# Layered attention and expert kernel: order of the last attention's work, lead of the maxima, stores by batch

### Which function is being tuned?

```python
x = x + L0_xattn(layernorm(x), ctx)       # 16 heads of 8, 512 keys, softmax
x = x + L0_ffn(layernorm(x))              # 16 experts, top 4, and a shared one
x = x + L1_xattn(layernorm(x), ctx)       # linear in x and in the mean of ctx
x = x + L1_ffn(layernorm(x))              # 8 experts, top 1 of 7, and a shared one
x = x + L2_xattn(layernorm(x), ctx)       # 16 heads of 8, causal, 256 keys
x = x + L2_ffn(layernorm(x))              # 8 experts, top 2
x = x + L3_xattn(layernorm(x), ctx, ctx)  # one head of 128, 512 keys
x = x + L3_ffn(layernorm(x))              # 64 experts, top 4
```

### What was edited?

In the last attention ACT makes the second copy of turned probabilities (its own semaphore), keys and values are projected ahead of the weighing, and the turn of x, the query projection and the logits of the next batch stand behind it. In attentions 0 and 2 LAG goes from 3 to 1 (stream a 15 heads ahead), some steps move to other heads, `attn` has two buffers, and a stack's DMA names four heads' keys of a row as one run. x is stored by batch at the end of layer 3's experts; `end_phase` is gone.

```diff
-        attn = sb("attn", [P, TPB, P], F32)
+        attn = sb("attn", [P, 2, TPB, P], F32)
...
         def stacked(stack_of, src, p, g, par):
-            slots_of = src[p, :, 64 * par:64 * par + 64, :].rearrange("s (d j) k -> s d j k", d=D)[:, :, 4 * g:4 * g + 4, :]
-            return stack_of[64 * par:64 * par + QROWS, p, 4 * g:4 * g + 4, :], slots_of
+            n = stack_of.shape[3]
+            slots_of = src[p, :, 64 * par:64 * par + 64, :].rearrange("s (d j) k -> s d (j k)", d=D)[:, :, 4 * g * n:(4 * g + 4) * n]
+            return stack_of[64 * par:64 * par + QROWS, p, 4 * g:4 * g + 4, :].rearrange("r j k -> r (j k)"), slots_of
...
-        LAG = 3
+        LAG = 1
...  (POOL: the split of the maxima)
-                        if h == LAG - 1:
+                        if h == 2:
                             split_max(chain, i, 1)
...
-                        if h == LAG + 7 and i + 1 < B:
+                        if h == 9 and i + 1 < B:
                             split_max(chain, i + 1, 0)
...  (DVE)
-                    reach(dve, turned_o, b)
+                    reach(dve, turned_o, b - 1)
...
-                        if h == 11 and i > 0:
+                        if h == 14 and i > 0:
                             add_to_x(i - 1)
...  (ACT)
-                        if h == LAG + 1:
+                        if h == 4:
                             keep_max(i, 1)
                         if h == 5 and i + 1 < B:
                             keep_v(i + 1)
-                        if h == 9 and i > 0:
+                        if h == 11 and i + 1 < B:
+                            keep_max(i + 1, 0)
+                        if h == 12 and i > 0:
                             keep_o(i - 1)
-                        if h == LAG + 9 and i + 1 < B:
-                            keep_max(i + 1, 0)
...  (PE)
-                        if h == 8:
+                        if h == 9:
                             reach(pe, full_k, 2)
                             reach(pe, bias_kept, 1 if causal else 0)
                             turn_max(0, 0)
...
+                            if h == 1:
+                                reach(pe, x_done, i - 1)
...
-                            if h == LAG + 1:
+                            if h == 4:
                                 reach(pe, full_q, min(i + 3, B))
                                 reach(pe, rows_m, 2 * i + 1)
                                 turn_max(i, 1)
...
-                            if h == 9 and i > 0:
-                                reach(pe, full_v, min(i + 2, B))
-                                reach(pe, rows_m, 2 * i + 2)
+                            if h == 11 and i + 1 < B:
+                                reach(pe, full_v, i + 2)
+                                turn_max(i + 1, 0)
+                            if h == 12 and i > 0:
+                                reach(pe, rows_m, min(2 * i + 3, 2 * B))
                                 turn_o(i - 1)
-                            if h == 10 and i > 0:
+                            if h == 13 and i > 0:
                                 project_o(i - 1)
-                            if h == LAG + 9 and i + 1 < B:
-                                reach(pe, full_v, i + 2)
-                                reach(pe, x_done, i)
-                                turn_max(i + 1, 0)
...  (layer3_attention, PE)
-                        need(pe, kept, 2 * b + t - 1)
+                        need(pe, (kept, kept_act)[t], b)
...
                 for b in range(B):
                     turn(b)
                     if b < B - 1:
-                        turn_x(b + 1)
                         project(b + 1)
                     weigh(b)
+                    if b < B - 1:
+                        turn_x(b + 1)
+                    project_out(b)
+                    if b < B - 1:
+                        project_q(b + 1)
+                        find_logits(b + 1)
                     if b >= 1:
                         pe.wait_ge(full_q, min(b + 2, B))
                         routes.pe_turn(pe, b - 1)
-                    if b < B - 1:
-                        find_logits(b + 1)
                     if b >= 2:
                         pe.wait_ge(full_v, min(b + 2, B))
                         routes.pe_rank(pe, b - 2)
-                    project_out(b)
...  (ACT)
                 for b in range(B):
+                    act.wait_ge(turned, 2 * b + 2)
+                    need(act, head_out, b)
+                    nc.scalar.copy(probT[:, :, P:2 * P], p_bank[1][:, :].rearrange("p (k q) -> p k q", k=KT)).then_inc(kept_act, 1)
                     if b >= 1:
                         routes.act_std(act, b - 1)
                     if b < B - 1:
-                        pre_keep(b + 1)
                         project(b + 1)
...
                     nc.scalar.copy(headT[:, :], o_bank[:, 0:TOK]).then_inc(head_kept, 1)
+                    if b < B - 1:
+                        pre_keep(b + 1)
+                        project_q(b + 1)
...  (DVE)
-                    for t in range(TPB):
-                        dve.wait_ge(turned, 2 * b + t + 1)
-                        need(dve, head_out, b)
-                        nc.vector.tensor_copy(probT[:, :, P * t:P * t + P], p_bank[t][:, :].rearrange("p (k q) -> p k q", k=KT)).then_inc(kept, 1)
+                    dve.wait_ge(turned, 2 * b + 1)
+                    need(dve, head_out, b)
+                    nc.vector.tensor_copy(probT[:, :, 0:P], p_bank[0][:, :].rearrange("p (k q) -> p k q", k=KT)).then_inc(kept, 1)
+                    dve.wait_ge(turned, 2 * b + 2)
...  (experts_phase, SyncE, layer 3)
+        def store_x(sp):
+            xs_out = c.out.rearrange("b (t p) d -> p (b t) d", p=P)
+            for b in range(B):
+                sp.wait_ge(back_used, K * TPB * (b + 1))
+                tiles = slice(TPB * b, TPB * b + TPB)
+                sp.dma_start(xs_out[:, tiles, :], c.x[:, TPB + TPB * b:TPB + TPB * b + TPB, :]).then_inc(c.x_stored, 16)
+            sp.wait_ge(c.x_stored, 16 * B)
...
-def end_phase(c, out):
-    nc = c.nc
-    stored = c.sem("x_stored")
-    with nc.Block() as block:
-        @block.sync
-        def _(sp):
-            sp.dma_start(out.rearrange("b (t p) d -> p (b t) d", p=P), c.x[:, TPB:, :]).then_inc(stored, 16)
-            sp.wait_ge(stored, 16)
```

More of the change, by code:

```diff
@@ L85, with __init__ @@
 class Core:
-    def __init__(self, nc, ctx):
-        self.nc, self.ctx = nc, ctx
+    def __init__(self, nc, ctx, out):
+        self.nc, self.ctx, self.out = nc, ctx, out
+        self.x_stored = self.sem("x_stored")
         self.used = []
@@ L677, in normalise @@
                     dve.wait_ge(norm_step, G + 1)
-                    reach(dve, turned_o, b)
-                    nc.vector.tensor_tensor(attn[:, :, :].rearrange("q t (h d) -> q t h d", h=H)[:, :, 4 * g:4 * g + 4, :], sums[:, :, :, 0:D],
+                    reach(dve, turned_o, b - 1)
+                    nc.vector.tensor_tensor(attn[:, b % 2, :, :].rearrange("q t (h d) -> q t h d", h=H)[:, :, 4 * g:4 * g + 4, :], sums[:, :, :, 0:D],
                                             over.unsqueeze(3).to_broadcast([P, TPB, 4, D]), ALU.mult).then_inc(norm_done, 1)
@@ L933, in turn_o @@
                     for t in range(TPB):
-                        last = nc.tensor.transpose(misc[:, P * t:P * t + P], attn[:, t, :], c.ident[:, :])
+                        last = nc.tensor.transpose(misc[:, P * t:P * t + P], attn[:, b % 2, t, :], c.ident[:, :])
                     last.then_inc(turned_o, 1)
@@ L1717, in layer3_attention @@
         logits, max_done, exp_done = sem("logits"), sem("max_done"), sem("exp_done")
-        turned, kept = sem("turned"), sem("kept")
+        turned, kept, kept_act = sem("turned"), sem("kept"), sem("kept_act")
         head_out, head_kept, out_done = sem("head_out"), sem("head_kept"), sem("out_done")
@@ L1751, in project, with project_q @@
                     last.then_inc(proj_v, 1)
+                def project_q(b):
                     pe.wait_ge(pre_kept, b + 1)
@@ L1778, in weigh @@
                 def weigh(b):
-                    pe.wait_ge(kept, 2 * b + 2)
+                    pe.wait_ge(kept, b + 1)
+                    pe.wait_ge(kept_act, b + 1)
                     pe.wait_ge(full_v, b + 1)
@@ L1795, in _ @@
                 project(0)
+                project_q(0)
                 find_logits(0)
@@ L2337, in _ @@
                 in_slots(T, slot)
+                if layer == 3:
+                    store_x(sp)
                 if layer == 2:
@@ L2505 @@
               layer2_attention, layer2_ffn, layer3)
-def end_phase(c, out):
-    nc = c.nc
-    stored = c.sem("x_stored")
-    with nc.Block() as block:
-        @block.sync
-        def _(sp):
-            sp.dma_start(out.rearrange("b (t p) d -> p (b t) d", p=P), c.x[:, TPB:, :]).then_inc(stored, 16)
-            sp.wait_ge(stored, 16)
 def build(nc, arg, out, phases=ALL_PHASES):
     with ExitStack() as ctx:
```

(3 more changed lines are left out.)

### What did one profiled run look like?

How to read it: one execution, slowest core, us unless ns; L and a number is a source line. 1 busy time by engine, 2 the same in 40 slices (tenths; PEclk the granted TensorE clock), 3 DMA queues, 4 the chain that set the end, 5 groups by cost and what they waited for, 6 DMA issues and landing times. The chain is left out here.

```text
span 1375.8 us, 22317 instructions
## 1 busy us (share of the span) xinstructions
PE 936.7 (68%) x6791; PEld 599.5 (44%) x6791; DVE 699.0 (51%) x2387; ACT 466.1 (34%) x977; POOL 478.7 (35%) x754
## 2 busy tenths in 40 slices
PE   3799998769978279954778973079967664199200
PEld 2233333244656159842333322079954443198100
DVE  5688888353233324345566534024436878466222
ACT  2378887641221112212455442012214443044000
POOL 2433340016510130042545431700022476543475
PEclk8599999968975589985677565589988876599655
DMA  6254562379999728513344310168841111277212
GB/s 207 66 174 150 170 198 90 108 305 419 419 379 408 303 93 234 160 45 96 128 138 145 122 63 11 51 199 239 234 141 45 46 58 40 62 210 209 71 53 68
DMA packets 122954, 218.63 MB, mean 159 GB/s; under 512 B 14714, under 2 KB 87180, under 8 KB 112980
## 3 DMA queue, kind: packets, MB, share of 16 engines
q1 hardware_dynamic: 111556, 196.71, 42.4%
q0 software_dynamic: 9216, 18.89, 4.7%
q10 hardware_dynamic: 2064, 1.57, 0.4%
HBM read 100.33 MB, written 116.39 MB: 158 GB/s over the span
## 5 line engine op out<-in xcount | busy, mean ns | idle before, releaser
L668 DVE TENSOR_REDUCE a_neg_max<-bank 128x1 f32<-128x512 f32 x256 | 163.0, 684 | 45.2 <-PE bank L863 43.2
L728 ACT ACTIVATE wb<-bank 128x512 f32<-128x512 f32 x256 | 145.2, 599 | 47.0 <-PE bank L885 46.5
L663 DVE CUSTOM_DVE_ANT_0 bank<-bank,a_tri 128x128 f32<-128x128 f32 (+1 forms) x256 | 84.4, 389 | 61.2 <-PE bank L858 60.5
L2384 PE MATMUL bank<-ident,e_xs 128*128 128x128 f32 x192 | 39.1, 287 | 98.0 <-DMA e_xs<-rows_in 61.3
L863 PE MATMUL bank<-a_KS,a_QS 48*128 48x512 bf16 x256 | 99.0, 420 | 9.4 <-issue 8.6
L885 PE MATMUL bank<-a_QS,a_KS 51*128 51x256 bf16 x512 | 93.9, 280 | 14.1 <-DMA a_QS<-a_m_rows 6.7
L2459 DVE TENSOR_TENSOR e_hT<-e_silu,bank 128x512 f32<-128x512 f32 x64 | 44.0, 688 | 97.7 <-ACT e_silu L2435 83.7
L2435 ACT ACTIVATE e_silu<-bank 128x512 f32<-128x512 f32 x64 | 38.2, 597 | 160.4 <-PE bank L2398 160.4
L903 PE MATMUL bank<-wb,a_V 128*9 128x256 f32 x1024 | 80.2, 387 | 7.5 <-ACT wb L728 5.8
L1978 POOL DMA_INDIRECT a_back<-rows_out,pos x32 | 31.5, 984 | 146.2 <-POOLq L2303 127.1
L1629 POOL DMA_INDIRECT rows<-xn,r_pos x64 | 64.4, 1006 | 51.2 <-DVE r_pos L1619 32.9
(11 more groups left out here) (351 smaller groups left out, 2121.4 us busy)
## 6 DMA issues: line engine op xcount, KB each, us to landing
rows<-wb SPq DMA_DIRECT2D x17, 4096.0 KB, 29.9
e_up_w<-in_f_w SPq DMA_DIRECT2D x64, 512.0 KB, 3.9
rows_in<-wa SPq DMA_DIRECT2D x8, 1024.0 KB, 9.4
wa<-in_f_w SPq DMA_DIRECT2D x8, 1024.0 KB, 7.4
rows_out<-e_y SPq DMA_DIRECT2D x32, 256.0 KB, 2.7
a_KS<-a_k_dram SPq DMA_DIRECT2D x32, 192.0 KB
wa<-in_f_w SPq DMA_DIRECT2D x8, 768.0 KB, 7.2
wb<-in_f_w SPq DMA_DIRECT2D x8, 768.0 KB, 25.3
```

The source lines that it names most:

```text
L663: nc.vector.tensor_tensor_reduce(out=a_bank[n % 3][:, near], in0=a_bank[n % 3][:, near], in1=tri[:, :, :].rearrange("q n k -> q (n k)")[:, ...
L668: nc.vector.tensor_reduce(least, a_bank[(2 * n + t) % 3][:, :], AX.X, ALU.max, negate=True).then_inc(max_done, 1)
L728: nc.scalar.activation(E[:, h % EBUFS, 512 * u:512 * u + 512], b_bank[u][:, :], ACT.Exp).then_inc(exp_done, 1)
L2384: return nc.tensor.transpose(x_bank[:, P * j:P * j + P], xs[:, k % 4, P * j:P * j + P], c.ident[:, :])
```

### How long did it take before?

| | |
|---|---|
| median of 3 runs | 1374.17 us (1372.29 to 1382.35) |
| profiled execution | 1377.46 us, span 1375.8 us |
| granted TensorE clock, mean | 0.779 |
| PE / PEld / DVE / ACT / POOL busy | 68% / 44% / 51% / 34% / 35% |
| heads of attention 0 | 54 to 267 us: PE busy 196.9 us, DVE 161.4, clock 0.96 |
| heads of attention 2 | 652 to 817 us: PE busy 136.4 us, DVE 93.7, clock 0.67 |
| attention 3, probT copies | 16 of 684 ns, first start 1039.8, last 1144.7 us |
| POOL's indirect DMAs in layer 3's loop | 1.26 us from one start to the next; last start 1184.7 us |

### What was predicted before the run?

Four stretches, each with its own limit: PE's waits for maxima in attentions 2 and 0, POOL's indirect DMAs in the last attention, the final store. 7 + 2 + 8 + 4 = 21 us, taken as 18: 1356 us, range 1345 to 1368.

### Faster or slower?

| | before | after |
|---|---|---|
| median | 1373.75 us, 19 runs (1366.15 to 1382.35) | 1369.92 us, 19 runs (1353.92 to 1381.42) |
| profiled execution | 1377.46 us, span 1375.8 | 1359.11 us, span 1357.5 |
| granted clock, mean | 0.779 | 0.785 |

A forecast was written before the change was run, and what follows sets the result against it.

The forecast's parts named there:

- The end: After the last sum: storing x by batch leaves a store of an eighth behind it, 4 us less.
- The last attention: Keys and values fill PE's wait for normalised rows, but POOL soon limits; 8 us less from POOL's own waiting.
- what can go is POOL's own waiting: Last attention: perhaps 4 of 8.3 us waiting behind the first scatter, plus 4 us by an earlier first scatter.
- Attention 2: Third attention: shorter waits for maxima, two heads' logits in the idle start, unhurried split; 7 us less in all.
- the first eight heads' maxima are now turned one head earlier: Attention 2: one head is about 1.3 us, so about half of 13 us of short waits goes.
- the split no longer has to hurry: Attention 2: POOL's split of the maxima, 4.6 us of PE waits, gets more time; part of the 7 us.
- Attention 0: First attention: of 6.7 us waiting for rows of maxima, 5.4 once at the start, 2 us goes.
- The way to the other side: Stacks needed two heads earlier come late; PE stops some 2.5 us in 14 batches, 1388 us; slower by over 1%: 0.04.

### Why was the prediction wrong?

The change came out faster, as forecast, by about 8.8 us (ratio 0.9936, 0.9913 to 0.9959) and not by 18, and its median of 1369.9 us lies just outside the range of 1345 to 1368. Of four terms one paid more than its forecast, the two largest paid little, and one nothing.

**The end, forecast 4 us: 5.5.** The main cause of the measured gain is the store by batch. The last store is issued 0.4 us after the start of the last sum instead of 4.5, and from there the span ends at 4.4 us instead of 9.9, both in the changed kernel and in the kernel before with the store alone changed. That kernel's own ratio, 0.998 with an interval of 0.9949 to 1.0011, agrees but would not show it. The forecast counted the 4.1 us ahead of the issue and nothing behind it; behind it 1.4 us went too, from 5.4 to 4.0.

**The last attention, forecast 8 us: about 0.3.** The step that failed is "what can go is POOL's own waiting ... perhaps 4 of the 8.3 us behind it, and 4 us by an earlier first scatter". I had written that POOL's 12 indirect DMAs at 1.26 us a batch are the batch period already, and then still took 8 us from the loop. POOL's waiting behind its first scatter was 8.3 us before and 8.5 after. The first scatter came 59.6 to 60.0 us after the phase's start in three executions of the old order with all scatters. In the new order it came at 58.1 in the profiled changed kernel, at 59.6 with this part alone (whose ratio was 1.0002), and at 61.7 in two more kernels. From the first load to the last scatter the old order took 165.8, 165.8 and 166.4 us and the new one 165.5, 165.6 and 165.6; the changed kernel's 163.8 is one execution, and 1.5 us of its lead over them lay ahead of the first batch's copy of weighted values (headT). From that copy to the eighth batch's all seven took 102.6 to 102.9 us. With half of the scatters left out the new order needs 67.3 us for the last five batches and the old one 73.2; with all, 77.8 and 76.1. So the engines' order was better, and POOL's count of DMAs took the gain. The Trainium skill, "DMA: Bandwidth & Descriptors", section "SWDGE vs HWDGE vs iDMA", has a GpSimd core compute each such transfer's descriptors in software; the 0.95 us busy and 0.30 us between them that POOL shows for every indirect DMA here agree with a cost per DMA on that engine.

**Attention 2, forecast 7 us: 2 to 3.** The step that failed is "the first eight heads' maxima are now turned one head earlier ... so about half of the 13 us of short waits goes". The turn came earlier, but SyncE's queue then issued the four loads of the next stack first, 0.7 to 0.8 us each. In the changed kernel the rows of the first seven batches left 3.1 to 5.0 us behind the start of their copy, where the kernel before had 0.4 us in its last six batches (up to 1.9 in another execution of that code). In the third batch, counted from the first logits of stream b, the copy started 4.2 us earlier and the rows left only 0.7 us earlier. The waits for rows were 22.2 us, beside 19.8 before and 22.8 in an execution of the old code at a like clock. Sent from ACT's queue the rows left 0.4 us behind their copy and the waits were 6.6 us. The Trainium skill, "DMA: Bandwidth & Descriptors", section "Issuing engines are not separate DMA queues", says that starting DMAs from several engines saves only the sequencer's issue time, usually small beside the transfer. That it is the issue time agrees; small it was not, 3.1 us of others' issues ahead of rows that landed some 3.5 us after their own. The forecast's "the split no longer has to hurry" failed as well: PE's waits for POOL's split of the maxima went from 4.6 to 6.0 us. What is left, 163.3 to 160.9 us at a clock near 0.70 and 169.8 to 166.9 near 0.63, fits the two heads of stream a moved into the idle start (some 1.3 us each by the forecast's estimate) or the 6.2 us that PE had stood in front of turning the maxima (2.3 of it for a sum into x), which are gone; no run tells these apart.

**Attention 0, forecast 2 us: none.** The start's wait fell from 5.4 to 3.7 us, and the phase ended 274.2 us into the span as before. Each later batch now waits about 1 us for rows behind the stack loads (5.0 us in six waits instead of 1.3 in one). Attentions 0 and 2 together, changed alone, measured 0.9997 (0.9966 to 1.0028).

**The way to the other side** that I named, stacks late for their earlier use, did not come in the changed kernel. It was near: with the rows put ahead of the stacks in the same queue PE waited 19.9 us for stacks in attention 2, and the kernel took 1396.2 us, 1.3% more than before.

**The pair of profiles** would have proved me right for a wrong reason: its spans, 1375.8 and 1357.5 us, differ by 18.3 us. Some 5 us of that lie in stages that the change does not touch, and some of the rest comes with a higher clock in attention 2.

### What carries over to other kernels?

When one engine already fills the period of a loop, count its instructions before counting what others win by a new order: nothing is won until that count falls. A small DMA that a wait hangs on should be looked at in the issuing queue, from the copy that feeds it to its own issue, before its producer is moved ahead. And a change whose parts are worth a few us each is read from stages, over several executions and at a like clock, not from one pair of spans.

### What did the runs show of the hardware?

- The same instructions of attention 2's heads took 163.3 us at a mean granted clock of 0.70, 165.1 at 0.67 and 169.8 at 0.63, in one execution each of three kernels that don't differ in that stage. That is a spread of half a per cent of the whole program.
- Four stack loads of 96 to 192 KB each occupy SyncE's queue 3.1 us, whatever their data still has to do; two loads of 6 KB occupy it 1.6 us.
- A closing block with one store of everything cost 4.1 us from the last sum to the issue and 5.4 us behind it. With a store of one eighth it was 0.03 and 4.0 us, of which the trace shows 1.8 us from issue to landing.
